# Seven small experts of a mixture-of-experts layer joined in three units, with seven weight slots

**Profile.** One profiled execution on the slowest core, in us unless ns is written; L12 is line 12 of the kernel. 1 busy time (PEld: TensorE's weight loads), 2 busy tenths in 40 slices (PEclk: granted clock), 3 DMA queues, 4 the chain that ended last, 5 costly groups with the idle time before them and its releaser, 6 DMA issues.

```text
span 533.8 us, 11375 instructions
## 1 busy us (share of the span) xinstructions
PE 481.8 (90%) x3913; PEld 417.2 (78%) x3914; DVE 218.4 (41%) x727; ACT 230.6 (43%) x554; POOL 140.3 (26%) x260
## 2 busy tenths in 40 slices
PE   1999997999999998789999999999999999999930
PEld 1988994777877877576677999898999999999920
DVE  3534534788878888720111112112222222222217
ACT  2744633766666664122222333343444444444414
POOL 0000101356766767810102221121221111111110
PEclk9999998999999999879999999999999999999975
DMA  8833694000000000179545577566779999998338
GB/s 232 276 116 119 223 382 163 2 4 30 32 24 22 30 22 27 61 195 284 142 123 155 165 209 219 163 218 210 214 236 284 291 266 274 286 284 266 95 102 272
DMA packets 66474, 89.64 MB, mean 168 GB/s; under 512 B 21750, under 2 KB 35936, under 8 KB 66422
## 3 DMA queue, kind: packets, MB, share of 16 engines
q1 hardware_dynamic: 61652, 80.23, 50.4%
q0 software_dynamic: 3792, 7.42, 4.2%
q10 hardware_dynamic: 978, 1.33, 0.9%
HBM read 70.41 MB, written 18.55 MB: 167 GB/s over the span
## 4 chain that ended last, share of the span: by engine, by line
PE 70%; DVE 4%; DMA 3%; issue 3%; POOL 2%; ACT 0%; POOLq 0%; DVEq 0%; SPq 0%; ACTq 0%
PE PS L1172 28%; PE PS L1162 14%; PE PS L1181 4%; PE PS L788 4%; PE PS L1191 3%; PE PS L963 3%; PE PS L1151 2%; PE PS L979 2%; PE PS L791 2%; PE PS L918 2%; PE PS L932 2%; PE PS L899 2%; DMA results<-arena 1%; DMA W<-results 1%; DMA slots<-row,slu 1%
## 5 line engine op out<-in xcount | busy, mean ns | idle before, releaser
L1172 PE MATMUL PS<-arena,W 128*128 128x128 f32 (+12 forms) x1024 | 163.6, 308 | 0.0
L1172 PEld LDWEIGHTS PS<-arena,W 128*128 128x128 f32 x1024 | 140.1, 191 | 17.3 <-issue 9.6
L771 ACT ACTIVATE arena<-PS,b12s 128x128 f32<-128x128 f32 (+12 forms) x128 | 50.9, 398 | 149.2 <-PE PS L1172 148.5
L584 POOL DMA_INDIRECT results<-arena x48 | 45.8, 954 | 239.9 <-DVE arena L1653 142.2
L1162 PE MATMUL PS<-arena,W 96*128 96x128 f32 (+12 forms) x512 | 77.4, 304 | 0.5 <-DVE arena L1638 0.5
L1162 PEld LDWEIGHTS PS<-arena,W 96*128 96x128 f32 x512 | 69.6, 191 | 5.1 <-issue 0.7
L766 ACT ACTIVATE arena<-PS,b12s 128x128 f32<-128x128 f32 (+12 forms) x128 | 50.9, 398 | 26.8 <-PE PS L1162 19.4
L1644 DVE COPY arena<-PS 64x128 f32<-64x128 f32 (+12 forms) x32 | 10.6, 331 | 112.6 <-PE PS L1181 112.6
L834 PE MATMUL PS<-tokwT,arena 128*128 128x192 f32 x256 | 44.3, 327 | 0.9 <-issue 0.5
L834 PEld LDWEIGHTS PS<-tokwT,arena 128*128 128x128 f32 x256 | 41.2, 190 | 1.4 <-issue 0.8
L1653 DVE COPY arena<-PS 128x192 f32<-128x192 f32 (+1 forms) x32 | 14.0, 439 | 67.1 <-PE PS L1191 67.1
(11 more groups left out here) (258 smaller groups left out, 690.0 us busy)
## 6 DMA issues: line engine op xcount, KB each, us to landing
W<-in_L_ffn_W_dram SPq DMA_DIRECT2D x32, 1024.0 KB, 7.0
W<-in_L_ffn_W_dram SPq DMA_DIRECT2D x32, 384.0 KB, 4.0
slots<-pad SPq DMA_DIRECT2D x1, 9312.0 KB, 29.8
arena<-in_x_dram SPq DMA_DIRECT2D x16, 512.0 KB, 4.9
W<-in_L_ffn_W_dram SPq DMA_DIRECT2D x32, 128.0 KB
W<-results SPq DMA_DIRECT2D x3, 768.0 KB, 6.2
arena<-slots SPq DMA_DIRECT2D x10, 194.0 KB, 2.5
arena<-slots SPq DMA_DIRECT2D x19, 97.0 KB, 5.2
```

Of the source, the lines that this page charges most:

```text
L584: pool.indirect_dma_start(out=results, out_offset=bass.IndirectOffsetOnAxis(ap=xs[k % 4][0:rows, c, D:D + 1].bitcast(u32), axis=0), in_=yb ...
L771: act.activation(h2b[:, m, 0:W], PS[:, L2_BANKS[m], 0:W], ACT.Gelu, bias=b12s[:, 4 + m, k:k + 1]).then_inc(sem("g2"), 1)
L1172: ins = pe.matmul(PS[:, L2_BANKS[m], 0:W], W2[slot][:, q, m * P:(m + 1) * P], h1b[:, q, 0:W], start=(q == 0), stop=(q == 3))
```

**Timings so far.**

- median of 3 runs: 537.39 us (536.29 to 538.24)
- the profiled execution: 535.69 us, span 533.8 us
- granted TensorE clock: 0.968
- TensorE matmul busy: 481.8 us (90%)
- ScalarE, VectorE, GpSimd busy: 230.6, 218.4, 140.3 us
- chain that ended last: TensorE 70%, of it L1172 (layer two) 28%, L1162 (layer one) 14%
- moved by DMA: 89.64 MB, mean 168 GB/s

**Computes.**

```
h = tok(x); h = concat(cls_tok, h)                 # 32 images x 65 tokens x 192
h = h + attention(layernorm(h))                    # 12 heads of 16, causal, with a sink column
xt = layernorm(h)
scores = softmax(xt @ gate_w.T); topk_w, topk_idx = top_k(scores, 2); topk_w /= topk_w.sum()
# for every expert e of 32 that a token chose:
a = gelu(xt @ W1[e] + b1[e])                       # 192 -> 512
a = gelu(a @ W2[e] + b2[e])                        # 512 -> 512
y = (a @ W3[e] + b3[e]) @ Wl[e] + bl[e]            # 512 -> 64 -> 192
h = h + sum over the two of topk_w * y
```

**Patch.** The last seven places (25 to 31) get widths of 64 (four of them) and 32 (three), and form three joined units: (29, 30, 31) with 32 rows each, (25, 26) and (27, 28) with 64 rows each. They are worked on beside places 3, 7 and 11. In a unit the rows of the members stand still in the array, each member in columns of its own (`at`), and the weights move, 512 columns at a time, in layers one and two; the bias is then added by VectorE and Gelu applied by ScalarE over 512 columns, and the result is turned back for the next layer. The ring of weights has seven slots; the three new ones lie where buffers of the embedding and the attention were (one in `early`, two in `region`). The rows of a place are requested two places behind its weights. GpSimd scatters the joined results member by member. The gates' semaphores are merged into fewer.

```diff
-WIDTHS = (344, 328, 304, 256, 216, 216, 192, 184, 176, 168, 160, 144, 136) + (P,) * 19
+WIDTHS = (344, 328, 304, 256, 216, 216, 192, 184, 176, 168, 160, 144, 136) + (P,) * 12 + (64,) * 4 + (32,) * 3
...
-RING = 4
+RING = 7
+ROWS_LAG = 2
+SPARE_SLOT = 3
+SINGLES = 25
+JOINT = (((29, 0, 32), (30, 32, 32), (31, 64, 32)), ((25, 0, 64), (26, 64, 64)), ((27, 0, 64), (28, 64, 64)))
+JOINT_AT = (3, 7, 11)
+UNITS = []
+for _k in range(SINGLES):
+    UNITS.append((_k,))
+    if _k in JOINT_AT:
+        UNITS.append(tuple(m[0] for m in JOINT[JOINT_AT.index(_k)]))
+ORDER = [k for u in UNITS for k in u]
+TURN = {k: i for i, k in enumerate(ORDER)}
+UNIT = {k: i for i, u in enumerate(UNITS) for k in u}
+JOINED = [m[0] for g in JOINT for m in g]
+LINKS = 15
...
+        SLOT = 6 * HID + 4 * BOT + D
+        for area in [early] + [region[:, i * SLOT:(i + 1) * SLOT] for i in range(RING - 5)]:
+            W1.append(area[0:HALF, 0:2 * HID].rearrange("p (c n) -> p c n", c=2))
+            W2.append(area[:, 2 * HID:6 * HID].rearrange("p (c n) -> p c n", c=4))
+            W3.append(area[:, 6 * HID:6 * HID + 4 * BOT].rearrange("p (c n) -> p c n", c=4))
+            WL.append(area[:, 6 * HID + 4 * BOT:SLOT])
+        joint_area = region[:, 2 * SLOT:2 * SLOT + 4 * HID + P]
+        b1p, b2p = joint_area[:, 0:HID], joint_area[:, HID:2 * HID]
+        hj = joint_area[:, 2 * HID:3 * HID]
+        hjT = joint_area[:, 3 * HID:4 * HID].rearrange("p (c n) -> p c n", c=4)
+        zj = joint_area[:, 4 * HID:4 * HID + P]
+        xjT = x2T[0]
+        xj = row
...
+        def weights(i):
+            return 80 * (i // RING + 1) - (16 if i % RING < 3 else 0)
...
+            def load_joined(g):
+                need(sp, "joint_sent", 16 * sum(len(JOINT[i]) for i in range(g - 1)))
+                if g:
+                    sp.wait_ge(sem("l4"), TURN[JOINT[g - 1][-1][0]] + 1)
+                for m, (k, at, rows) in enumerate(JOINT[g]):
+                    one = bass.ds(sp.value_load(expert_i[0:1, k:k + 1], min_val=0, max_val=EXPERTS - 1), 1)
+                    sp.dma_start(xj[g % 2][m][0:rows, :], slots[bass.ds(place_in_slots(k), rows), :]).then_inc(sem("joint_in"), 16)
+                    sp.dma_start(b1p[at:at + rows, :], b1[one, :].broadcast_to([rows, HID])).then_inc(sem("joint_in"), 16)
+                    sp.dma_start(b2p[at:at + rows, :], b2[one, :].broadcast_to([rows, HID])).then_inc(sem("joint_in"), 16)
+            def load_rows(k):
+                if k >= SINGLES:
+                    return
+                chunks = len(parts(k))
+                base = place_in_slots(k)
+                if k >= 4:
+                    sp.wait_ge(sem(f"sent{k % 4}"), sent(k - 4))
+                sp.dma_start(xs[k % 4][:, 0:chunks, :], slots[bass.ds(base, chunks * P), :].rearrange("(c p) d -> p c d", p=P)).then_inc(sem(f"xs_in{k % 4}"), 16)
+            def load_expert(i):
+                k = ORDER[i]
+                slot = i % RING
                 e = sp.value_load(expert_i[0:1, k:k + 1], min_val=0, max_val=EXPERTS - 1)
-                base = sp.value_load(base_i[0:1, k:k + 1], min_val=0, max_val=(EXPERTS - 1) * CAP)
-                slot, n = k % RING, len(parts(k))
-                if k >= RING:
-                    sp.wait_ge(sem("l4"), k - RING + 1)
-                load_first(slot, e, sem(f"w1_in{slot}"))
-                if k == 0:
-                    for i in range(NT - 4, NT):
-                        scattered(sp, i, i)
-                if k >= 4:
-                    load_rest(slot, e, sem(f"w2_in{slot}"), sem(f"w3_in{slot}"))
-                    sp.wait_ge(sem(f"sent{k % 4}"), sent(k - 4))
-                sp.dma_start(xs[k % 4][:, 0:n, :], slots[bass.ds(base, n * P), :].rearrange("(c p) d -> p c d", p=P)).then_inc(sem(f"xs_in{k % 4}"), 16)
-                if k < 4:
-                    load_rest(slot, e, sem(f"w2_in{slot}"), sem(f"w3_in{slot}"))
+                if i >= RING:
+                    sp.wait_ge(sem("l4"), i - RING + 1)
+                load_first(slot, e, sem(f"w1_in{i}" if i < 3 else f"w_in{slot}"))
+                if i == 0:
+                    for n in range(NT - 4, NT):
+                        scattered(sp, n, n)
+                if i < 4:
+                    load_rows(k)
+                load_rest(slot, e, sem(f"w_in{slot}"))
+                if i >= 4 + ROWS_LAG:
+                    load_rows(ORDER[i - ROWS_LAG])
+                for g in range(len(JOINT)):
+                    if i + 1 == TURN[JOINT[g][0][0]]:
+                        load_joined(g)
...
+            def joint_turn_rows(g, k):
+                pe.wait_ge(sem("g1"), 4 * k + 2)
+                pe.wait_ge(sem("joint_in"), joint_in(g))
+                for m, (pos, at, rows) in enumerate(JOINT[g]):
+                    for q in range(2):
+                        ins = pe.transpose(PS[0:HALF, 2, q * P + at:q * P + at + rows], xj[g % 2][m][0:rows, q * HALF:(q + 1) * HALF],
+                                           ident[0:rows, 0:rows])
+                ins.then_inc(sem("joint"), 1)
+            def joint_layer1(g):
+                for pos, at, rows in JOINT[g]:
+                    i = TURN[pos]
+                    pe.wait_ge(sem(f"w_in{i % RING}"), weights(i))
+                pe.wait_ge(sem("joint"), link(g, 2))
+                for q in range(2):
+                    for pos, at, rows in JOINT[g]:
+                        ins = pe.matmul(PS[at:at + rows, 1, :], xjT[:, q, at:at + rows], W1[TURN[pos] % RING][:, q, :],
+                                        start=(q == 0), stop=(q == 1), skip_group_check=True)
+                ins.then_inc(sem("joint"), 1)
+            def joint_turn(g, bank, n):
+                pe.wait_ge(sem("joint"), link(g, n - 1))
+                rows = joint_rows(g)
+                for c in range(4):
+                    ins = pe.transpose(PS[:, bank, c * P:c * P + rows], hj[0:rows, c * P:(c + 1) * P], ident[0:rows, 0:rows])
+                ins.then_inc(sem("joint"), 1)
+            def joint_layer2(g, k):
+                pe.wait_ge(sem("g2"), 4 * k + 1)
+                pe.wait_ge(sem("joint"), link(g, 7))
+                for q in range(4):
+                    for pos, at, rows in JOINT[g]:
+                        ins = pe.matmul(PS[at:at + rows, 5, :], hjT[:, q, at:at + rows], W2[TURN[pos] % RING][:, q, :],
+                                        start=(q == 0), stop=(q == 3), skip_group_check=True)
+                ins.then_inc(sem("joint"), 1)
+            def joint_layer3(g, k):
+                pe.wait_ge(sem("joint"), link(g, 12))
+                pe.wait_ge(sem("z"), 2 * k + 2)
+                for pair in (JOINT[g][0:2], JOINT[g][2:]):
+                    for q in range(4):
+                        for pos, at, rows in pair:
+                            m = UNITS[UNIT[pos]].index(pos)
+                            half = BOT * (m % 2)
+                            ins = pe.matmul(PS[half:half + BOT, 7, m // 2 * rows:(m // 2 + 1) * rows], W3[TURN[pos] % RING][:, q, :],
+                                            hjT[:, q, at:at + rows], start=(q == 0), stop=(q == 3), skip_group_check=True)
+                ins.then_inc(sem("joint"), 1)
+            def joint_layer4(g):
+                pe.wait_ge(sem("joint"), link(g, 15))
+                for m, (pos, at, rows) in enumerate(JOINT[g]):
+                    half, col = BOT * (m // 2), P + m % 2 * D
+                    pe.matmul(PS[half:half + rows, 7, col:col + D], zj[0:BOT + 1, at:at + rows], WL[TURN[pos] % RING][0:BOT + 1, :],
+                              start=True, stop=True).then_inc(sem("l4"), 1)
             turn_rows(0)
             keep_warm(12, 3)
-            for k in range(EXPERTS):
+            for k in range(SINGLES):
+                g, f = joint_at(k), joint_at(k - 1)
                 layer1(k)
+                if joint_at(k - 2) is not None:
+                    pe.wait_ge(sem("y_out"), UNIT[JOINT[joint_at(k - 2)][0][0]] + 1)
                 if k:
                     layer3(k - 1)
+                if f is not None:
+                    joint_turn(f, 6, 11)
                 layer2(k, 0)
+                if g is not None:
+                    joint_turn_rows(g, k)
+                if f is not None:
+                    pe.wait_ge(sem("joint"), link(f, 12))
                 layer2(k, 1)
                 if k:
                     layer4(k - 1)
+                if f is not None:
+                    joint_layer3(f, k - 1)
+                if g is not None:
+                    joint_layer1(g)
                 layer2(k, 2)
-                if k + 1 < EXPERTS:
+                if f is not None:
+                    joint_layer4(f)
+                if k + 1 < SINGLES:
                     turn_rows(k + 1)
+                if g is not None:
+                    joint_turn(g, 2, 6)
                 layer2(k, 3)
-            layer3(EXPERTS - 1)
-            layer4(EXPERTS - 1)
+                if g is not None:
```

(184 more changed lines are left out.)

94 lines of the change are left out of this document (52 added, 42 removed).

**Effect.** The edit cost 4.3% of the run time.

| | before | after |
|---|---|---|
| median (range) | 537.29 us (536.29 to 538.24) | 560.38 us (555.58 to 562.1) |
| span of the profiled execution | 533.8 us | 557.1 us |
| TensorE busy, 235 to 540 us | 275.3 us, 1,996 records | 268.9 us, 1,768 records |
| granted TensorE clock in it | 0.96 | 0.93 |

After to before is 1.0433 (95% interval 1.0391 to 1.0476): the kernel is slower by 23 us. The forecast was 522 us, range 511 to 534.

What follows compares the result with a forecast made beforehand. The prediction took TensorE to bound the expert stage. From 537.4 us it took off 21 us for joining seven experts and added 5 us for new chains, giving 521.4 us; it forecast 522, range 511 to 534.

Steps and rivals of the forecast that it cites:

- the one on transfers: Expert stage: DMA is full at 400 us, but TensorE never waits for it; seven slots put weights further ahead.
- Seven experts removed, 46 us, and 25.6 us for the units: Expert stage: seven 128-wide experts at 6.6 us each go, three joined units cost 25.6 us; 21 us less.
- Layers one and two of the triple: Joined units: two records share each slot, so 8.0 us for the triple and 5.3 us for a pair.
- The remainder of the units: Turns, layers three and four of joined units, included in estimates of 7.5, 7.5 and 10.6 us per unit.
- The price of a record at 344 columns: Expert stage: a record at 344 columns takes 10/40 = 0.25 us, transposes included.
- The 0.87 ns per column: Matmul time goes with moving columns: some 0.87 ns per column, two records to a matmul.
- Members run beside each other: Joined units: members in different array columns run together, two records per slot, as layer three's halves do; the gain hangs on it.
- 5 us for the chains of bias add and Gelu: Joined units: 512-column bias add and Gelu, some 1.1 us each; 1 to 2 us charged a unit, 5 in all.
- The way to the other side: Members' matmuls run one after another, giving back 18.6 us; with 5 us of waits, 540 us; chance of slower 0.08.
- The end of the kernel stays as it is: After the last expert: the end of the kernel stays as it is.
- the sum for the joining: Whole kernel: 537.4 - 21 + 5 = 521.4 us; chance of faster 0.87.

**Why the prediction was wrong.**

It forecast 522 us; the kernel took 560.38 us. The step that failed is the one on transfers, which were put at nothing: DMA is full, "but TensorE never waits for it, and seven slots put the weights further ahead". It looked at weights alone. The rows of tokens are transfers too, and the change moves their request. The main cause of the slowdown is that request: with rows asked for right behind their own weights and nothing else changed, the kernel took 524.75 us, 35.6 us less, and with rows one position behind it took 537.0 us. In the profile of the change TensorE waits 31.1 us in nine waits for rows, where before it was 1.5 us, and its clock was granted at 0.93 instead of 0.96 of full from 235 us on, with another 11.7 us of busy time against the run with early rows.

- **Where the request came from.** Rows are asked for two positions behind their weights, and that turn first waits for layer four of the position seven back, so five back from the rows' own. As long as all positions are single experts, that is early: with seven slots and the same lag but no joined units the kernel took 536.19 us and waited 1.2 us. Joined positions stand in the ring as two or three, but pass in one turn of TensorE. Behind the first unit, five positions back is two turns back, and the rows of place 4 went out at 298.30 us for a use at 297.6 us. The waits of 7.08 and 5.81 us, at places 4 and 5, come from this. A wait of 6.54 us, at place 10, comes from a second gate: its rows were asked for behind the loads of the third unit, which wait for layer four of the second, 15.5 us. One of 4.49 us, at place 16, comes from the scatters of joined results, which wait for each other and hold a buffer of rows. These gates stand in the diff.
- **Seven experts removed, 46 us, and 25.6 us for the units: right in kind.** TensorE's busy time from 235 us on fell from 275.3 to 257.2 us with early rows, 18.1 us where 21 were forecast. The sizes inside were off both ways. Layers one and two of the triple take 5.2 us, not 8.0; those of a pair 5.2 us, as forecast 5.3. The remainder of the units comes to some 12 us by difference (46 - 18.1 - 15.6), not 7; the 46 us in it are the forecast's own estimate. The price of a record at 344 columns, 0.25 us, was read from a window that holds short transposes too: layer one's sixteen records there took 4.87 us, 0.30 us each. The 0.87 ns per column that the sum uses fits that.
- **Members run beside each other: right, and more so.** The forecast read from layer three that two records share a slot. All three members' records of the triple start within 0.01 us of each other.
- **5 us for the chains of bias add and Gelu: not needed.** With early rows TensorE shows no wait for a bias add or Gelu of a unit, only 0.2 us without a named releaser ahead of one joined layer. What stood there instead was 7 us more of waits for rows (8.5 against 1.5).
- **The way to the other side** was named as members running one after another, 540 us. It did not occur: the members ran together, and the kernel was slower all the same. With their matmuls ordered member by member, and early rows, the kernel took 529.4 us; even then a second member started four records ahead of its turn, so members wholly one after another were not measured.
- **The end of the kernel stays as it is: right.** From the last layer four to the end of the span it is 21 us with early rows and 21 us before.

So the sum for the joining came near, 521.4 us by the forecast's terms and 524.75 us with the rows early, and part of that is luck: 2.8 us too much for the triple and 5 us for chains that cost nothing stood against some 5 us too little for the rest of the units and 7 us of waits for rows. Of the 39 us between 521.4 and 560.38, the late request is 35.6.

The clock took its part. Behind the 7.08 us wait, eight records of 256 columns took 3.67 us instead of 1.99: the lower of the two levels, 1.2 instead of 2.4 GHz. The Trainium skill, in "TensorE: Matmul & The Clock Gate", section "Why this matters for your kernels", warns of idle gaps between bursts of matmuls, after which the clock is halved. The trace agrees at the waits of 7.08, 5.81, 6.54, 3.90 and 4.49 us, all followed by slow records; behind the wait of 0.85 us the turn of the rows took 0.64 us, its length at full clock. The length of a wait alone does not decide it: with early rows the turn behind a wait of 2.33 us took 0.64 us, and with the rows ahead of the weights the turn behind one of 1.90 us took 1.09 us.

What stays open is what would remove the 6.8 us of waits left at places 8 and 12 with early rows (2.33 and 4.47 us). Both chains of waits go back through SyncE's requests of weights and not through a scatter: the rows went out at 344.97 and 394.02 us and took 7.9 and 8.3 us to land. Putting the rows ahead of the weights of the same turn, and still asking for them two positions late, took 1.0024 times the kernel before, with waits of 22.5 us in its profile, among them 7.47 us at place 8. There the scatter that frees its buffer and the requests of earlier weights ended together near 351.4 us. No run asks for the rows early and also ahead of their weights.

**What to carry to other kernels.**

When a ring's positions no longer stand for equal times, every wait written as "so many positions back" has to be read again in time: name for each transfer the instruction that opens its gate, and the instruction that needs it. Small transfers count as much as large ones: loads of 0.1 to 0.3 MB of rows behind late gates cost 35.6 us here, and the joining of seven experts saved 12.7 (537.44 to 524.75 us). A deeper ring for the weights gave nothing here without joined units, 536.19 us beside 537.44: TensorE had not waited for weights before.

**What the runs showed of the hardware.**

In the trace, matmuls of 512 columns whose outputs lie in different columns of the array start together, three at a time, every 0.43 us, though each takes its own moving data over all 96 or 128 rows. The Trainium skill, in "TensorE: Matmul & The Clock Gate", section "Part 3: Packing small matmuls — row/col tiling", says that matmuls in different tiles of the array run concurrently, and gives 2.38 times for three column tiles; here three members took the time of one. The same section says that matmuls start strictly in the order of the program. By that rule no record of a member would start before the last record of the member ahead has started. The trace does not agree: with members issued one after another, the second member's first record started at 304.63 us, ahead of three records of the first that come before it in the program (305.05, 305.48 and 305.91 us). The measurement decides.
